# The second expert product by output halves, and a prologue with its table transfers and weight turns in another order

**Trace summary.** The page is one execution under the profiler, slowest core; times in us unless marked ns, Lnnn a source line. Parts: engine busy times, 40 slices in busy tenths (PEclk is TensorE's granted clock), DMA queues, the critical chain, the costliest instruction groups (busy, mean ns, idle before and its releaser), DMA issues.

```text
span 286.6 us, 7899 instructions
## 1 busy us (share of the span) xinstructions
PE 254.3 (89%) x3113; PEld 216.3 (75%) x3113; DVE 185.7 (65%) x416; ACT 124.5 (43%) x226; POOL 63.9 (22%) x81
## 2 busy tenths in 40 slices
PE   3897693999999999999999999669788889989995
PEld 3897583899688899778899878446566689977773
DVE  5747410677946767956767955865989556755553
ACT  3444340354426444426544516252357744543231
POOL 8601400121530121531121431243313000000000
PEclk9999697999999999999999999959999999999999
DMA  6800694952014782004910704821999600001222
GB/s 210 300 5 8 166 256 140 195 172 77 2 25 121 127 242 73 0 13 117 147 15 7 285 2 111 152 31 30 199 194 195 265 5 5 5 18 59 72 75 73
DMA packets 35735, 30.07 MB, mean 105 GB/s; under 512 B 21088, under 2 KB 31616, under 8 KB 35712
## 3 DMA queue, kind: packets, MB, share of 16 engines
q1 hardware_dynamic: 35712, 29.74, 42.7%
HBM read 23.34 MB, written 4.33 MB: 97 GB/s over the span
## 4 chain that ended last, share of the span: by engine, by line
PE 68%; DVE 8%; DMA 8%; SPq 8%; issue 4%; ACT 2%; POOL 1%; DVEq 0%; ACTq 0%
PE bank L362 22%; PE bank L352 18%; PE bank L438 6%; PE bank L615 5%; PE bank L420 5%; SPq L292 4%; PE bank L451 3%; PE bank L645 3%; DMA bias_tab<-tab_scratch 3%; DMA tab_scratch<-tab_fill 3%; PE bank L596 3%; DMA k_bd<-kT 2%; DVE xn L874 2%; DVE perm_bd L1092 1%; PE bank L564 1%
## 5 line engine op out<-in xcount | busy, mean ns | idle before, releaser
L1175 POOL TENSOR_TENSOR score<-score,row_max 128x512 f32<-128x512 f32 x16 | 16.8, 1050 | 78.9 <-DVE row_max L903 78.9
L849 DVE TENSOR_TENSOR xT_low<-bank,xT_high 128x512 fp32r<-128x512 f32 x32 | 20.8, 687 | 13.2 <-ACT xT_high L685 13.1
L685 ACT CAST xT_high<-bank 128x512 fp32r<-128x512 f32 x32 | 17.7, 593 | 20.5 <-PE bank L352 20.3
L352 PEld LDWEIGHTS bank<-ident,interT 128*128 128x128 f32 x128 | 19.9, 254 | 6.8 <-issue 5.8
L352 PE MATMUL bank<-ident,interT 128*128 128x128 f32 x128 | 22.8, 322 | 0.9 <-DVE interT L665 0.9
L420 PE MATMUL bank<-k_bd,q_eo 128*32 128x128 f32 x512 | 17.4, 289 | 4.9 <-DMA k_bd<-kT 4.9
L813 ACT COPY dispT<-bank 128x512 f32 (+1 forms) x32 | 16.9, 590 | 9.7 <-PE bank L565 9.7
L438 PE MATMUL bank<-v_bd,probT 128*32 128x128 f32 x512 | 18.7, 291 | 2.3 <-issue 2.3
L420 PEld LDWEIGHTS bank<-k_bd,q_eo 128*32 128x32 f32 x512 | 14.5, 116 | 7.4 <-DMA k_bd<-kT 5.1
L1134 DVE COPY mixed<-bank 128x512 f32<-128x512 f32 x16 | 11.1, 692 | 13.8 <-PE bank L352 13.8
L352 PE MATMUL bank<-ident,x_sb 128*128 128x128 f32 x128 | 18.4, 286 | 0.8 <-DVE xT_low L849 0.7
(11 more groups left out here) (121 smaller groups left out, 566.0 us busy)
## 6 DMA issues: line engine op xcount, KB each, us to landing
x_sb<-x SPq DMA_DIRECT2D x16, 512.0 KB, 4.9
f_sb<-L_ffn_f SPq DMA_DIRECT2D x8, 512.0 KB, 12.6
v_bd<-v_scratch SPq DMA_DIRECT2D x16, 240.0 KB, 4.3
k_bd<-kT SPq DMA_DIRECT2D x16, 128.0 KB, 2.4
v_scratch<-v_sb SPq DMA_DIRECT2D x4, 512.0 KB, 3.4
f_early<-L_ffn_f SPq DMA_DIRECT2D x4, 512.0 KB, 5.3
f_late<-L_ffn_f SPq DMA_DIRECT2D x4, 512.0 KB, 6.2
out<-y_sb SPq DMA_DIRECT2D x16, 128.0 KB, 1.7
```

What stands on the lines that cost most here:

```text
L352: last = nc.tensor.transpose(bank[i][0:m, n:n + k], s, ident[0:k, 0:k])
L685: nc.scalar.copy(dst, bank[i][:, :]).then_inc(high_done[i] if done is None else done, 1)
L849: nc.vector.tensor_tensor(dst, bank[i][:, :], high_part.bitcast(F32), ALU.subtract).then_inc(copied[i], 1)
L1175: nc.gpsimd.tensor_tensor(rows, rows, row_max[:, t, :].unsqueeze(2).broadcast_to([P, 16, KEYS]), ALU.subtract).then_inc(shifted, 1)
```

**Starting point.**

| what | value |
|---|---|
| time, median of 3 runs | 290.74 us (290.34 to 292.48) |
| the profiled execution, its own time | 288.4 us |
| its span in the profile | 286.6 us |
| busy PE (TensorE matmul) | 254.3 us, 89% |
| busy PEld (TensorE weight load) | 216.3 us, 75% |
| busy DVE (VectorE) | 185.7 us, 65% |
| busy ACT (ScalarE) | 124.5 us, 43% |
| chain that ended last, by engine | PE 68%, DVE 8%, DMA 8%, SPq 8% |
| DMA `k_bd<-kT`, 16 issues, median from issue to landing | 2.4 us |
| DMA `x_sb<-x`, 16 issues of 512 KB, median from issue to landing | 4.9 us |

**Task.**

```python
h = einsum('bhid,oi,od->bho', x, weighted_sum, weight)
# attention over 13 neighbours, 16 heads of 16
qkv = layernorm(h) @ qkv_w.T + qkv_b
attn = softmax(q * 16 ** -0.5 . k[neighbours] + rpb[offset])
h = h + (attn . v[neighbours]) @ proj_w.T + proj_b
# experts: in every group of 32 tokens each (e, s) picks the token of the largest logit
grouped = layernorm(h).reshape(4, 16, 32, 256)
logits = einsum('bgtd,des->bgtes', grouped, controller) + tie
perm = (logits == max(logits, axis=t))
dispatched = einsum('bgtd,bgtes->bgesd', grouped, perm)
inner = relu(einsum('bgesd,desf->bgesf', dispatched, f1) + bias)
intermediate = einsum('bgesf,esfd->bgesd', inner, f2)
out = h + einsum('bgesd,bgtes->bgtd', intermediate, perm)
```

**Modification.** There are two parts. In the expert stage, `contract` makes the first 128 output columns of all experts and then the other 128; each visit of a pair of banks now holds four slots of one half in place of two slots of both. `interT` is two tensors, one for each half, with the 128 experts of a group next to each other, so that the copies out of PSUM read with a step of 64 floats and write runs of 8 floats, and `turn_mixed` reads 128 contiguous floats. The slots of experts are numbered anew for that (`expert`), which makes 16 loads of `f2` from 8 and four of `f_bias` from two. In the prologue, the fill of the DRAM table is issued ahead of x, small loads go behind the 18 table copies, and the spread of `bias_tab` goes ahead of `v_bias`, `p_bias`, `tie` and `f_bias`. The token passes of batch 0 wait separately (the first on the high parts of x, the second on the low parts of the weights, the third on the low parts of x), and the qkv and proj weights are turned after all token products, in banks of their own (4, 6, 5 and 7; keys first).

```diff
-PREP = (3, 2)
-HIGH0 = (2, 1)
+PREP = (1, 0)
+HIGH0 = (0, 0)
 X0 = (0, 0)
-WIDE0 = 1
+WIDE0 = 2
+QKV_BANK = (4, 6, 5)
 def expert(q, j):
-    return 8 * (q // 2) + 4 * (j // 2) + 2 * (q % 2) + j % 2
+    return 16 * (q // 4) + 8 * (j // 2) + 2 * (q % 4) + j % 2
...
-        interT = place("interT", 2, EXPERTS, NG)
+        interT_b = place("interT_b", NG, EXPERTS)
...
+        interT = (place("interT_a", NG, EXPERTS), interT_b)
...
             sp.dma_start(w_taps_sb[:, :, :], w_taps.rearrange("(o p) d -> p o d", p=P)).then_inc(tok_w_loaded, 16)
+            sp.wait_ge(tab_masked, 1)
+            sp.dma_start(tab_scratch.rearrange("v a q n r -> (v a q) (n r)"), tab_fill[0:96, :]).then_inc(tab_loaded, 16)
             load_x(0, None)
...
-            sp.wait_ge(tab_masked, 1)
-            sp.dma_start(tab_scratch.rearrange("v a q n r -> (v a q) (n r)"), tab_fill[0:96, :]).then_inc(tab_loaded, 16)
-            sp.dma_start(qkv_bc[:, :], qkv_b.rearrange("(r p) -> p r", p=P)[:, 0:4]).then_inc(vec_loaded, 16)
-            for q2 in range(2):
-                sp.dma_start(f_bias_sb[q2:SLOTS:2, :].rearrange("g (j f) -> g j f", j=2),
-                             f_bias.rearrange("e s f -> (e s f)").rearrange("(g j q f) -> q g j f", j=2, q=2, g=16)[q2]).then_inc(f_bias_loaded, 16)
-            sp.dma_start(ctl_sb[:, :, :], controller.rearrange("(k p) e s -> p k (e s)", p=P)).then_inc(ctl_loaded, 16)
             sp.wait_ge(tab_loaded, 16)
...
+            sp.dma_start(qkv_bc[:, :], qkv_b.rearrange("(r p) -> p r", p=P)[:, 0:4]).then_inc(vec_loaded, 16)
+            sp.dma_start(ctl_sb[:, :, :], controller.rearrange("(k p) e s -> p k (e s)", p=P)).then_inc(ctl_loaded, 16)
+            sp.wait_ge(tab_loaded, 16 * (1 + runs))
+            for quad in range(4):
+                sp.dma_start(bias_tab[:, quad, :], bass.AP(tab_scratch.tensor, 32 * 256, [[0, 4], [256, 32], [1, 256]])).then_inc(tab_spread, 16)
...
-            sp.wait_ge(tab_loaded, 16 * (1 + runs))
-            for quad in range(4):
-                sp.dma_start(bias_tab[:, quad, :], bass.AP(tab_scratch.tensor, 32 * 256, [[0, 4], [256, 32], [1, 256]])).then_inc(tab_spread, 16)
+            for q4 in range(4):
+                sp.dma_start(f_bias_sb[q4:SLOTS:4, :].rearrange("g (j f) -> g j f", j=2),
+                             f_bias.rearrange("e s f -> (e s f)").rearrange("(g j q f) -> q g j f", j=2, q=4, g=8)[q4]).then_inc(f_bias_loaded, 16)
             load_x(1, X0[1])
...
-                for q2 in range(2):
-                    sp.dma_start(f2_sb[32 * j:32 * j + 32, q2:SLOTS:2, :],
-                                 f2_d.rearrange("(g j q a f) d -> j a q f g d", j=2, q=2, a=2, g=16)[j // 2, j % 2, q2]).then_inc(f2_loaded, 16)
+                for q4 in range(4):
+                    sp.dma_start(f2_sb[32 * j:32 * j + 32, q4:SLOTS:4, :],
+                                 f2_d.rearrange("(g j q a f) d -> j a q f g d", j=2, q=4, a=2, g=8)[j // 2, j % 2, q4]).then_inc(f2_loaded, 16)
...
+            def first_token_products(t, part):
+                i, s = 2 + t % 2, t % 2
+                if part == 0:
+                    for k in range(2):
+                        pe.wait_ge(high_done[k], t + 1)
...
+                if part == 1 and t == 0:
+                    for k in range(4, 8):
+                        pe.wait_ge(copied[k], 1)
+                if part == 2:
+                    for k in range(2):
+                        pe.wait_ge(copied[k], t + 1)
+                lhs, rhs = ((xT_high, w_tok_high), (xT_high, w_tok_low), (xT_low, w_tok_high))[part]
+                for k in range(8):
+                    last = nc.tensor.matmul(bank[i][:, 0:C], lhs[:, s, k, :], rhs[:, k, :], start=(part == 0 and k == 0), stop=(part == 2 and k == 7))
...
-            token_products(2, X0, 0, 0)
-            turn_qkv_weights(0)
-            turn_qkv_weights(1)
-            token_products(3, X0, 0, 0)
-            turn_qkv_weights(2)
+            for t in range(TILES):
+                first_token_products(t, 0)
+                if t == 0:
+                    first_token_products(0, 1)
+                if t + 1 < TILES:
+                    turn_x(0, t + 1, X0)
+                if t > 0:
+                    first_token_products(t, 1)
+                first_token_products(t, 2)
+            for n in (1, 0, 2):
+                turn_qkv_weights(n)
             pe.wait_ge(proj_turned, 2)
-            turn4(1, PREP[1] + 3, [proj_turn[:, o, a * P:(a + 1) * P] for a in range(2) for o in range(2)])
-            pe.wait_ge(f_bias_loaded, 32)
+            turn4(7, 1, [proj_turn[:, o, a * P:(a + 1) * P] for a in range(2) for o in range(2)])
+            pe.wait_ge(f_bias_loaded, 64)
             turn4(0, PREP[0] + 3, [f_bias_sb[0:32, :]])
...
-            def contract(rnd):
...
+            def contract(half, rnd):
...
+                for m in (2 * rnd, 2 * rnd + 1):
+                    n = 8 * half + m
                     for s in PAIR_BANKS[n % 3]:
                         room(s, MIX0[s] + n // 3)
...
+                    for q in range(4 * m, 4 * m + 4):
+                        for jp, s in enumerate(PAIR_BANKS[n % 3]):
+                            rows, at_col = slice(64 * jp, 64 * jp + 64), (q % 4) * P
+                            last = nc.tensor.matmul(bank[s][:, at_col:at_col + P], f2_sb[rows, q, half * P:(half + 1) * P],
+                                                    inner_bd[rows, q, :, :].rearrange("p a g -> p (a g)"),
+                                                    start=True, stop=True, tile_position=(64 * jp, 0))
...
-            contract(0)
+            contract(0, 0)
             expand(2)
-            contract(1)
+            contract(0, 1)
             expand(3)
-            contract(2)
-            contract(3)
+            contract(0, 2)
+            contract(0, 3)
+            for rnd in range(4):
+                contract(1, rnd)
...
-                    turn4(i, COMB0[i] + t // 2, [interT[:, half, :, 4 * t + c] for c in (2 * a, 2 * a + 1) for half in range(2)])
+                    turn4(i, COMB0[i] + t // 2, [interT[half][:, 4 * t + c, :] for c in (2 * a, 2 * a + 1) for half in range(2)])
...
-            first = 4 * (2 * n + jp)
-            copy(interT[:, :, first:first + 4, :], bank[s].rearrange("p (a e g) -> p a e g", a=2, e=4)).then_inc(copied[s], 1)
+            first = 16 * (n % 8) + 8 * jp
+            copy(interT[n // 8][:, :, first:first + 8], bank[s].rearrange("p (e g) -> p g e", e=8)).then_inc(copied[s], 1)
```

More of the change, by code:

```diff
@@ L172, in build @@
         innerT = place("innerT", SLOTS, NG)
+        interT = (place("interT_a", NG, EXPERTS), interT_b)
+        at[0] = x_cur_from
         mixed = place("mixed", 2, 4, C)
         y_sb = place("y_sb", 4, C)
+        assert at[0] <= v_bd_from
         at[0] = xn2_from
@@ L186, in build @@
         w_mixed, q_consts = sem("w_mixed"), sem("q_consts")
-        w_high_done = sem("w_high_done")
+        w_high_done, qkv_high_done = sem("w_high_done"), sem("qkv_high_done")
         high_done = [sem(f"high_done{i}") for i in range(2)]
@@ L373, in turn_qkv_weights @@
                 pe.wait_ge(qkv_w_loaded, 16)
-                turn4(n % 2, X0[n % 2] + TILES + n // 2, [qkv_sb[:, r, k * P:(k + 1) * P] for r in (2 * n, 2 * n + 1) for k in range(2)])
+                turn4(QKV_BANK[n], 1, [qkv_sb[:, r, k * P:(k + 1) * P] for r in (2 * n, 2 * n + 1) for k in range(2)])
             def turn_x(b, t, base):
@@ L459, in route @@
                                          for k in range(2)]).then_inc(filled[2], 1)
+            def first_token_products(t, part):
[4 more added lines that the diff above has]
+                    if t == 0:
+                        pe.wait_ge(w_high_done, 4)
+                    room(i, t // 2)
+                if part == 1 and t == 0:
[7 more added lines that the diff above has]
+                    last = nc.tensor.matmul(bank[i][:, 0:C], lhs[:, s, k, :], rhs[:, k, :], start=(part == 0 and k == 0), stop=(part == 2 and k == 7))
+                if part == 2:
+                    last.then_inc(filled[i], 1)
             turn_token_weights()
             turn_x(0, 0, X0)
[L463 to L469, removed]
-            token_products(2, X0, 0, 0)
-            turn_qkv_weights(0)
-            turn_qkv_weights(1)
-            token_products(3, X0, 0, 0)
-            turn_qkv_weights(2)
+            for t in range(TILES):
+                first_token_products(t, 0)
+                if t == 0:
+                    first_token_products(0, 1)
[6 more added lines that the diff above has]
+                turn_qkv_weights(n)
             pe.wait_ge(proj_turned, 2)
-            turn4(1, PREP[1] + 3, [proj_turn[:, o, a * P:(a + 1) * P] for a in range(2) for o in range(2)])
-            pe.wait_ge(f_bias_loaded, 32)
+            turn4(7, 1, [proj_turn[:, o, a * P:(a + 1) * P] for a in range(2) for o in range(2)])
+            pe.wait_ge(f_bias_loaded, 64)
             turn4(0, PREP[0] + 3, [f_bias_sb[0:32, :]])
```

(46 more changed lines are left out.)

**Predicted.** TensorE was taken to bound the end and SyncE's DMA chain the prologue. The sum was 290.7 - 8.0 - 4.5 = 278.2 us, rounded up to 278.5 us for a late `f_bias`; range 274.5 to 282.5 us.

**Outcome.** Faster: a run takes 3.9% less time than it did.

The changed kernel takes 280.23 us (278.66 to 280.76, 4 runs), the kernel before, timed with it, 290.92 us (290.34 to 292.48): ratio 0.9613, 95% interval 0.9581 to 0.9644. The profiled execution took 280.02 us with a span of 278.2 us; that of before took 288.4 us with 286.6 us, and no timed run of before was as short. So the spans differ by 8.4 us where the medians differ by 10.7, and the missing 2.3 us have to be looked for in runs. One later run of the kernel before was slow (320.82 us at a mean granted clock of 0.748); the ratios leave it out, and without it the median of its set would be 290.85 and not 290.94 us.

What follows compares the result with a forecast made beforehand.

Steps and rivals of the forecast that it cites:

- The end: Last stage: contiguous `interT` brings a tile from 1.94 to about 1.44 us, 8.0 us won over 16 tiles.
- No new stall: Second product: the contraction keeps its matmuls and copies, 7.39 us for 128 instructions, with no stall from the halves.
- The prologue: Start of the kernel until `k_bd` lands at 47.8 us: SyncE's chain of DMAs gets shorter, about 4.5 us won.
- The larger term: Prologue: the spread of `k_bd` shortens because x starts some 4 us earlier, about 3 us won.
- the keys themselves hardly move: Prologue: token products end some 1.4 us sooner, but ScalarE waits for `f_bias`, landing near 29 us.
- The feared way to a slower kernel: Contraction waits for doubled copies (+7 us), late `f2` loads (+4 us), prologue gain lost: near 294 us; chance of slower 0.02.

**Why the prediction was right in its sum and wrong in its terms.**

The main cause of the 10.7 us is the order in which SyncE issues the prologue's DMAs: with that order alone the old kernel took 283.32 us in place of 290.94, -7.6 us. In its profile the loop over the images begins at 47.02 us; in two profiles with the old order it begins at 52.00 and 54.05 us. The expert results laid out by group gave the rest: with the expert part alone the kernel took 286.78 us in place of 291.32, -4.5 us. The two together come to 12.1 us and the change has 10.7. The 1.4 us between lie within the two intervals, about 1.8 us either way each; a part may be that the change loads `f_bias` late in four pieces, where the run of the order alone has two.

- *The end, forecast as -8.0 us because the eight transposes per tile would fall from 1.37 to 0.87 us.* The mechanism was right: TensorE bounds this stage and the step of 64 floats in the weight loads cost it. With only that step put back the changed kernel took 285.61 us in place of 280.23, and the load 256 ns in place of 140. The size was off: the eight transposes take 1.02 us per tile and not 0.87, so 16 tiles win 5.4 us. The 0.87 us was read from eight transposes of x, which stand between other wide products. In the changed trace the eight transposes start 0.11 us apart, as those of x do, and about 0.15 us more goes into the passage from the narrow last product and back to it. A price taken from another stage brought that stage's neighbours with it.
- *"No new stall" from making the second product by halves, forecast as 0.* From the first expert product to the first transpose it takes 25.76 us and took 24.46, so 1.3 us of the end's gain are given back. About 0.6 us of that is the order by halves, by the chains: the rounds of the second product are half as long, so TensorE changes between the two products after 32 instructions and not 64, and the same instructions take longer. The other 0.75 us is in pauses, 1.15 and 0.48 us where before had one of 0.88, and these are not shown to come from the halves: the old kernel with 40 transposes added far ahead, its expert stage untouched, paused there for 1.49 and 0.86 us and took 26.35 us. The profile names no releaser for the pauses. The DMA view has loads of instructions in this stretch; whether TensorE waits for one was not tried.
- *The prologue, forecast as -4.5 us.* Alone it was -7.8 us. The larger term, 3 us from a shorter spread of the keys, had the right effect and the wrong reason: x was to start some 4 us earlier and be out of the way. In the changed kernel x is issued only 0.4 us earlier (30.21 for 30.65 us). What changed is that `bias_tab`, issued at 20.14 us and not 28.27, no longer runs beside it, so x lands in 4.7 us in place of 11.2 and the keys' spread, behind it, in 2.4 us in place of 4.1 (medians). A step that failed outright is "the keys themselves hardly move". They moved 3.1 us the wrong way, from 38.0 to 41.1 us, since TensorE idled 5.11 us until `f_bias` landed at 31.4 us (forecast: 29). With `f_bias` loaded early the kernel takes 276.12 us, so this mistake of the change is worth 4.1 us (3.3 by the ratios to the kernel before in each set), and the forecast counted 0.3 us for it.
- *What the sum left out.* TensorE's clock. Before, it idled 4.9 us until `k_bd` landed, and the scores behind ran at a granted clock of 0.66 in one profile and 0.50 in another of the same prologue: 4.16 and 5.35 us for instructions that take 2.76 us at 1.00. With TensorE kept busy over that gap by 40 transposes, and `k_bd` landing only 0.2 us earlier, the scores took 2.83 us and the old kernel 288.02 us in place of 290.94. The new DMA order removes the gap itself, since values are still being made when the keys land.
- *The base of the sum.* The terms were read from an execution of 288.4 us and taken off a median of 290.7. That execution was the shortest of before's, with a part of the scores at the full clock; the other profile with that prologue entered the loop 2.05 us later. So the prologue was worth more in the median than this trace could show. The timed runs carry no trace, but each has its mean granted clock on record: in the two later sets of the kernel before, five runs at 0.968 to 0.970 took 289.55 to 290.11 us and eight at 0.962 to 0.965 took 290.75 to 292.82 us. The profile that the forecast read has 0.969, the other one 0.964, so the median run fits the second profile. Where in those runs the clock was low is not shown.
- *The feared way to a slower kernel: strided copies out of PSUM that take twice as long, and late loads of `f2`.* Nothing of it came: the copies with a stride out of PSUM kept 0.69 us on VectorE and 0.59 us on ScalarE, and the 16 loads of `f2` held up no expert product that the chain shows.

That the sum came within 1.7 us of the result is luck: the end and the order by halves won about 3.5 us less than forecast, and the prologue alone 3.3 us more; what is left is that the two gains do not add up in full.

**What to carry to other kernels.**

Where a transpose or a weight load reads SBUF with a step, move the step to the engine with slack that writes the tile: here the step cost the writers nothing, and TensorE 116 ns per load and 0.35 us per eight transposes, since the loads overlap. Price such a gain by the distance between starts, plus what the passage to its neighbours costs in that very stage. When transfers are put in another order, look at each small one that an engine waits for in program order: 16 KB of biases that come last held TensorE for 5.11 us. And count an idle gap of TensorE together with the clock of what runs behind it, over more than one execution.

**What the runs showed of the hardware.**

A weight load of 128 float32 columns took 140 ns from contiguous floats and 256 ns with a step of 64 floats; the matmul behind it went from 273 to 311 ns. The Trainium skill's page "SBUF — State Buffer", section "Door 1: The DMA port swizzle", speaks of 16-byte lines in SBUF and of a penalty for an access that crosses to a new one; the trace agrees in direction, with 116 ns on such a load, but only this one step was run, so where the penalty begins is not shown. The formula of the Trainium skill's page "TensorE: Matmul & The Clock Gate", section "LDWEIGHTS (loading the stationary operand)", goes by the number of columns alone; here two loads of 128 columns differ by the factor 1.8, so the measurement decides.

Forty float32 transposes in the gap ahead of the scores, 4.53 us of work, kept the granted clock at 1.00 through the 4.6 us before the scores and in them. Without them TensorE did nothing in that stretch, and the clock in the scores was 0.66 in one profile and 0.50 in another. So filling a gap with useless work made a kernel 2.9 us faster.
